# A graph network on one core: edge scores in units of four, and the block products of the value sum one piece to a step

### Which function is being tuned?

```python
qkv = (h @ Wqkv + bqkv).reshape(n, 3, H, DH)          # H = 8 heads, DH = 32
scores = jnp.einsum('ehd,ehd->eh', q[src], k[dst])    # per edge: the score stage
...
he = (v[src] * sa[:, :, None]).reshape(-1, D)         # the value stage from here on
agg = jax.ops.segment_sum(he, dst, num_segments=n)
x = triplet_h + agg
y = layernorm(x, ln_res_g, ln_res_b)
y = jax.nn.gelu(y @ W_in + b_in, approximate=False) @ W_out + b_out
return x + y
...
slice_weights = jax.nn.softmax((x_mid @ W_slice + b_slice) / temp, axis=-1)
slice_token = jnp.einsum('bhnc,bhng->bhgc', fx_mid, slice_weights)
```

### What was edited?

In the score stage the loops are unrolled into 208 units of four steps. The one-hot rows are made by one `tensor_scalar` per step, into sixteen slots, two units ahead; two steps share a bank, and one multiplication covers two steps; the reduction of a unit comes between the two multiplications of the next. In the value stage three blocks instead of two are in flight. The pieces of TensorE's block products are put on other places, the two slice products in parts, so that each of the 17 steps of a round has at most one piece; the down product goes to the free half of another bank. VectorE only makes the divisors of the slice softmax; the division itself is eight scaled copies on ScalarE. The one-hot chunks of VectorE move from places 6 and 15 to 8 and 12. In the first part of the diff the removed lines are those of `edge_scores` above and are left out.

```diff
@@ -1357,85 +1357,88 @@
-    NU = STEPS // 4
-    psT = [m.ps[4], m.ps[5]]
+    U = 4
+    NU = (ETILES + NT - 1) // U
+    psT = m.ps[4:6]
+    slot = lambda st: m.rows[:, st % (4 * U), :]
...
         @block.scalar
         def _(s):
+            for u in range(NU):
                 s.wait_ge(turned, u + 1)
+                if u >= 2:
+                    s.wait_ge(keys, 2 * (u - 1))
+                s.activation(oht[:, u % 2].rearrange("p k e -> p (k e)"), psT[u % 2][:, :], ACT.Copy).then_inc(turn_out, 1)
         @block.gpsimd
         def _(g):
+            for st in range(NU * U):
+                if st >= BATCH:
+                    g.wait_ge(mult, (st - BATCH) // 2 + 1)
                 g.indirect_dma_start(g8[:, st % BATCH, :], None, m.qt,
                                      bass.IndirectOffsetOnAxis(ap=m.TSI[:, st:st + 1], axis=0)).then_inc(landed[st % BATCH], 16)
...
         @block.tensor
         def _(pe):
+            def turn(u):
+                pe.wait_ge(onehot, U * (u + 1))
+                if u >= 2:
+                    pe.wait_ge(turn_out, u - 1)
+                for k in range(U):
+                    mm = pe.transpose(psT[u % 2][:, k * P:(k + 1) * P], slot(U * u + k), m.ident[:, :])
+                mm.then_inc(turned, 1)
+
+            turn(0)
+            for u in range(NU):
+                if u + 1 < NU:
+                    turn(u + 1)
+                win = window_values(nc, m.win[0:1, U * u:U * u + U], mybir.EngineType.PE)
                 pe.wait_ge(turn_out, u + 1)
+                for j in range(2):
+                    p = 2 * u + j
+                    if p >= 4:
+                        pe.wait_ge(mult, p - 3)
+                    for k in range(2):
+                        mm = pe.matmul(m.ps[p % 4][:, k * D:(k + 1) * D], oht[:, u % 2, 2 * j + k, :], at(m.AGG3, win[2 * j + k])[:, 0:D],
+                                       start=True, stop=True)
+                    mm.then_inc(keys, 1)
 
         @block.vector
         def _(v):
+            def columns(u):
+                if u >= 4:
+                    v.wait_ge(turned, u - 3)
+                for st in range(U * u, U * u + U):
+                    v.tensor_scalar(slot(st), m.iota[:, :], m.TDR[:, st:st + 1], None, ALU.is_equal).then_inc(onehot, 1)
+
+            def multiply(p):
+                u, st = p // 2, 2 * p
+                v.wait_ge(keys, p + 1)
+                for i in range(2):
+                    v.wait_ge(landed[(st + i) % BATCH], 16 * ((st + i) // BATCH + 1))
+                if u >= 2:
+                    v.wait_ge(reduced, u - 1)
+                v.tensor_tensor(pr[:, u % 2, 2 * (p % 2):2 * (p % 2) + 2, :].rearrange("p k d -> p (k d)"), m.ps[p % 4][:, :],
+                                m.G[:, st % BATCH * D:(st % BATCH + 2) * D], ALU.mult).then_inc(mult, 1)
+
+            def reduce(u):
+                v.wait_ge(mult, 2 * u + 2)
+                v.tensor_reduce(sc3[:, U * u:U * u + U, :].rearrange("p s h -> p (s h)"),
+                                pr[:, u % 2].rearrange("p k (h e) -> p (k h) e", h=H), AX, ALU.add).then_inc(reduced, 1)
+
+            columns(0)
+            columns(1)
+            for u in range(NU):
+                if u + 2 < NU:
+                    columns(u + 2)
+                multiply(2 * u)
+                if u:
+                    reduce(u - 1)
+                multiply(2 * u + 1)
+            reduce(NU - 1)
...
-    END = (NT + 2) * SPI
+    END = NT * SPI + 46
 
     def places(st):
 
-        return [(st // SPI - 1 - j, st % SPI + j * SPI) for j in range(2) if 0 <= st // SPI - 1 - j < NT]
+        return [(st // SPI - 1 - j, st % SPI + j * SPI) for j in range(3) if 0 <= st // SPI - 1 - j < NT]
...
-                    if u == 9:
+                    if u == 4:
                         a.wait_ge(turned1, i + 1)
...
-                    if u in (12, 14):
-                        h = u // 2 - 6
+                    if u in (8, 10):
+                        h = u // 2 - 4
...
-                    if u == 21:
+                    if u == 19:
...
+                    if u == 21:
                         a.wait_ge(norm2, i + 1)
...
-                    if u == 24:
+                    if u == 23:
...
-                    if u == 26:
+                    if u == 34:
...
-                    if u == 28:
+                    if u == 39:
...
                         for h in range(H):
                             a.activation(lg3[:, h, :], psB[:, h * G:(h + 1) * G], ACT.Exp, bias=s_.mx[:, h:h + 1]).then_inc(exp_out, 1)
+                    if u == 41:
+                        a.wait_ge(divisor, i + 1)
+                        if i >= 2:
+                            a.wait_ge(w_out[i % 2], 16 * (i // 2))
+                            a.wait_ge(tok, i - 1)
+                        for h in range(H):
+                            a.activation(e.wst[:, i % 2, h * G:(h + 1) * G], lg3[:, h, :], ACT.Copy, scale=s_.sm[:, h:h + 1]).then_inc(made, 1)
...
-                v.tensor_tensor(e.x3[:, k, :], psA[:, 0:D], e.xb[:, k, :], ALU.add).then_inc(y_read, 1)
+                v.tensor_tensor(e.x3[:, k, :], psT[:, D:2 * D], e.xb[:, k, :], ALU.add).then_inc(y_read, 1)
...
-            def weights(i, t):
-                k = i % 2
+            def divisors(i, t):
                 v.wait_ge(exp_out, H * (i + 1))
+                if i:
+                    v.wait_ge(made, H * i)
                 v.tensor_reduce(s_.sm, lg3, AX, ALU.add).then_inc(quot, 1)
-                v.wait_ge(quot, 3 * i + 1)
+                v.wait_ge(quot, 2 * i + 1)
                 v.reciprocal(s_.sm, s_.sm).then_inc(quot, 1)
-                v.wait_ge(quot, 3 * i + 2)
-                v.tensor_scalar(s_.sm, s_.sm, col(m.valid, t), None, ALU.mult).then_inc(quot, 1)
-                v.wait_ge(quot, 3 * i + 3)
-                if i >= 2:
-                    v.wait_ge(w_out[k], 16 * (i // 2))
-                    v.wait_ge(tok, i - 1)
-                v.tensor_tensor(e.wst[:, k, :].rearrange("p (h g) -> p h g", h=H), lg3,
-                                s_.sm.unsqueeze(2).broadcast_to([P, H, G]), ALU.mult).then_inc(made, 1)
+                v.wait_ge(quot, 2 * i + 2)
+                v.tensor_scalar(s_.sm, s_.sm, col(m.valid, t), None, ALU.mult).then_inc(divisor, 1)
...
-                    if r in (6, 6 + QUEUE):
-                        c = st // SPI * 2 + (r > 6) + 1
+                    if r in (8, 12):
+                        c = st // SPI * 2 + (r > 8) + 1
...
                 for i, u in places(st):
                     if u == 1:
                         scales(i, 0, mv1, rs1, nm1, sd1, dev1, norm1)
+                    if u == 18:
+                        joined(i)
                     if u == 20:
-                        joined(i)
-                    if u == 22:
                         scales(i, 1, mv2, rs2, nm2, sd2, dev2, norm2)
-                    if u == 28:
+                    if u == 37:
                         shift(i)
-                    if u == 30:
-                        weights(i, home[i])
+                    if u == 40:
+                        divisors(i, home[i])
...
                 for i, u in reversed(places(st)):
-                    if u == 9:
+                    if u == 3:
                         pe.wait_ge(zed1, i + 1)
                         if i:
-                            pe.wait_ge(turn2_read, i)
+                            pe.wait_ge(turn2_read, i - 1)
+                            pe.wait_ge(y_read, i)
...
-                    if u in (11, 12, 13, 14):
-                        h = (u - 11) // 2
-                        if u == 11:
+                    if u in (6, 7, 8, 9):
...
                             pe.wait_ge(turn1_read, 2 * i + 2)
+                            if i >= 2:
+                                pe.wait_ge(fx_out, i - 1)
                             if i:
-                                pe.wait_ge(fx_out, i)
-                        if u == 13 and i:
-                            pe.wait_ge(exp_out, H * i)
-                        for f in (2 * (u - 11), 2 * (u - 11) + 1):
+                                pe.wait_ge(gelu, F * i - 4)
+                        if u == 8:
+                            if i >= 2:
+                                pe.wait_ge(exp_out, H * (i - 1))
+                            if i:
+                                pe.wait_ge(gelu, F * i)
+                        for f in (2 * (u - 6), 2 * (u - 6) + 1):
...
-                    if u in (15, 16, 17, 18):
-                        if u == 15:
-                            pe.wait_ge(gelu, F * i + 4)
-                            pe.matmul(psA[:, 0:D], m.ones[0:1, :], e.b2, start=True, stop=False)
-                        for f in (2 * (u - 15), 2 * (u - 15) + 1):
+                    if u in (11, 12, 13, 14):
+                        if u == 11:
+                            if i:
+                                pe.wait_ge(y_read, i)
+                                pe.wait_ge(turn2_read, i)
```

(101 more changed lines are left out.)

### What does the profiler show before the change?

One profiled execution on the slowest core, in us unless ns is written; L12 is line 12 of the kernel. 1 busy time (PEld: TensorE's weight loads), 2 busy tenths in 40 slices (PEclk: granted clock), 3 DMA queues, 4 the chain that ended last, 5 costly groups with the idle time before them and its releaser, 6 DMA issues. The chain is left out here.

```text
span 6731.6 us, 73759 instructions
## 1 busy us (share of the span) xinstructions
PE 5163.5 (77%) x18824; PEld 3314.9 (49%) x18825; DVE 3696.5 (55%) x8481; ACT 2036.4 (30%) x4626; POOL 3415.2 (51%) x3404
## 2 busy tenths in 40 slices
PE   0499999999998888887547666666058888888876
PEld 0244445555554666666424444444035555555545
DVE  2522215555554666666476666666566666666642
ACT  0133335555553333333212111111013333333331
POOL 0000007777775766666304777777145555555520
PEclk9999999999999888888778888888568888888879
DMA  4233346666664333333333333333333333333314
GB/s 135 80 149 150 147 165 182 194 192 195 191 195 156 104 101 101 101 102 102 66 106 113 98 98 98 99 98 99 41 88 92 93 92 91 94 92 92 94 51 147
DMA packets 354334, 788.39 MB, mean 117 GB/s; under 512 B 85798, under 2 KB 179010, under 8 KB 353602
## 3 DMA queue, kind: packets, MB, share of 16 engines
q0 software_dynamic: 160960, 438.39, 23.4%
q1 hardware_dynamic: 193026, 345.99, 15.2%
HBM read 513.71 MB, written 270.39 MB: 116 GB/s over the span
## 5 line engine op out<-in xcount | busy, mean ns | idle before, releaser
L673 POOL DMA_INDIRECT G<-hrel,TCI x1666 | 1640.9, 985 | 1514.2 <-POOLq L569 870.1
L724 DVE TENSOR_TENSOR R<-bank,R 128x257 f32 (+2 forms) x2498 | 1064.0, 426 | 1168.8 <-PE bank L716 350.9
L551 PE MATMUL bank<-R,SC 128*128 128x512 f32 x3136 | 1432.7, 595 | 4.1 <-ACT SC L801 2.1
L1654 POOL DMA_INDIRECT G<-vt,TSI x832 | 891.4, 1071 | 836.8 <-DVE GS L1727 431.0
L1388 POOL DMA_INDIRECT G<-qt,TSI x832 | 855.1, 1028 | 552.5 <-DVEq L1422 299.2
L551 PEld LDWEIGHTS bank<-R,SC 128*128 128x128 f32 x3136 | 589.2, 190 | 567.0 <-issue 525.1
L1856 PE MATMUL bank<-GS,OH 128*128 128x264 f32 x1664 | 624.4, 478 | 207.1 <-DVE R L724 194.8
L1406 PE MATMUL bank<-R,GS 128*128 x1664 | 624.1, 498 | 177.3 <-DVE R L1433 162.4
L1088 PE MATMUL bank<-G,OH 128*128 128x256 f32 x1666 | 557.3, 449 | 240.7 <-DVE R L724 215.7
L1433 DVE TENSOR_TENSOR R<-bank,G 128x256 f32<-128x256 f32 x832 | 341.5, 421 | 384.9 <-DMA G<-qt,TSI 295.4
L1406 PEld LDWEIGHTS bank<-R,GS 128*128 128x128 f32 x1664 | 345.3, 237 | 403.7 <-issue 368.7
(11 more groups left out here) (396 smaller groups left out, 6519.0 us busy)
## 6 DMA issues: line engine op xcount, KB each, us to landing
hrel<-SC SPq DMA_DIRECT2D x392, 512.0 KB, 2.8
G<-hrel,TCI POOLq DMA_INDIRECT x1666, 2.8
G<-qt,TSI POOLq DMA_INDIRECT x832, 2.8
G<-vt,TSI POOLq DMA_INDIRECT x832, 2.8
x<-R SPq DMA_DIRECT2D x2, 6272.0 KB, 20.0
R<-x SPq DMA_DIRECT2D x98, 128.0 KB, 2.8
wsl<-R SPq DMA_DIRECT2D x49, 256.0 KB, 2.1
R<-wsl SPq DMA_DIRECT2D x49, 256.0 KB, 2.8
```

What stands on the lines that cost most here:

```text
L551: last = pe.matmul(bank[:, :], ht[:, k, c, :], wt[:, c, 2 * p:2 * p + 2, :].rearrange("p r o -> p (r o)"), start=(c == 0), stop=(c == 1))
L673: g.indirect_dma_start(m.G[:, (s % BATCH) * D:(s % BATCH + 1) * D], None, rows, bass.IndirectOffsetOnAxis(ap=m.TCI[:, s:s + 1], axis=0)).t ...
L724: v.tensor_tensor(acc, banks[s % len(banks)][:, 0:width], acc, ALU.add).then_inc(added, 1)
L1654: g.indirect_dma_start(g8[:, st % BATCH, :], None, m.vt, bass.IndirectOffsetOnAxis(ap=m.TSI[:, st:st + 1], axis=0)).then_inc(landed[st % B ...
```

### How fast was the old version?

| | us |
|---|---|
| median of 3 runs (lowest to highest) | 6739.22 (6739.0 to 6742.94) |
| the profiled execution: time, and its span | 6733.46, 6731.6 |
| score stage: first to last start of its gathers | 3602.7 to 4710.1 |
| value stage: first to last start of its gathers | 4929.9 to 6462.9 |
| busy in 3700 to 4700 (scores): PE, DVE, ACT, POOL | 677.17, 627.90, 111.93, 771.54 |
| busy in 5000 to 6000 (values): PE, DVE, ACT, POOL | 839.34, 662.96, 369.11, 580.37 |
| one one-hot of 128 x 1024 (L1126), started at 4000.31 | 1.22 |
| the gather (L1388) that started at 4000.74, under it | 1.60 |
| mean exponential of 128 x 64 on ACT (L1717) | 0.330 |

### What was expected?

It took GpSimd's gathers to pace the scores, and GpSimd, VectorE and TensorE to pace each other in the values, none full. Sum: 6739 - 63 (scores) - 156 (values) = 6520 us, range 6430 to 6640.

### Faster or slower?

Run time went down by 2.8%.

The kernel after takes 6553.9 us (6549.95 to 6555.94), the one before in the same runs 6741.1 us: a ratio of 0.9721 with an interval of 0.9704 to 0.9738. The first to the last gather of the score stage take 1042.2 us instead of 1107.4 (65 less), those of the value stage 1413.2 instead of 1533.0 (120 less); together 185 of the 187 us.

What follows compares the result with a forecast made beforehand.

Steps and rivals of the forecast that it cites:

- Scores: Score stage: one-hot rows made per step shorten GpSimd's mean gather from 1.029 to 0.953 us; 63 us less over 832 steps.
- room for the extra instructions: Score stage: VectorE's about 4.1 us a unit of four stays below the 5.0 us of four gathers, off the path.
- Values: Value stage: less waiting between engines, with the division moved off VectorE, brings back 150 to 160 us; 156 in the sum.
- one piece to a step: Value stage: leaves the three banks enough lead against VectorE's waits for TensorE's sums, 0.32 us a step before.
- The 60%: Value stage: share expected back of the 266 us that 832 steps would wait; 150 to 160 us, division included.
- The division of the slice softmax: Value stage: moving it takes 0.69 us a block, 34 us, off VectorE.
- The way to the other side: Value stage: early transposes and eight divisions lengthen ScalarE's queue; 127 us lost, about 6803 us; slower 0.08.

### Why the time was right, and the step on the value stage wrong

The forecast was 6520 us, in a range of 6430 to 6640; measured were 6554 us, 187 less than before.

- **Scores, forecast 63 us less, measured 65: right, and shown both ways.** The cause is the form of the one-hot. Made for eight steps by one 128 x 1024 tensor_tensor of 1.22 us, it holds up the gather that GpSimd starts meanwhile. In the kernel before, 104 of the 832 gathers started so and took 1.59 us in the mean instead of 0.95, which is 67 us. With only this form put back into the changed kernel the stage lost 88 us; with only this form changed in the old kernel it won 67 us (1107.4 to 1040.1) and the kernel 1.0%. VectorE had room for the extra instructions, as forecast: a unit of four steps costs it 3.7 us and its gathers 5.0, and it went on waiting for landings, 315 us of the stretch from 3650 to 4600 us.
- **Values, forecast 156 us less, measured 120: the size was 36 us too high and the mechanism was wrong.** The forecast said that one piece to a step leaves the three banks a lead, so that 60% of VectorE's 266 us of waiting for sums come back. That wait fell by 43 us (252 to 209). With the two slice products whole again, each still alone in its step, the kernel was no slower (6544 us). The 60% was a guess; that it lay near what came back in another way is luck.
- **The main cause in the values, as the traces show it: TensorE's block products stand in other steps of the round of 17.** The same products took 1182 us of TensorE's time instead of 1263, at a granted clock of 0.89 instead of 0.85, and it stood idle for 231 us instead of 270; together that is the 120. Steps 9 to 16 are full of TensorE's work in both kernels (busy for 15.9 of 16.4 us, then 11.3 of 11.4), so they became 5.1 us shorter when work left them. Steps 0 to 8, where VectorE has its quotient, statistics and window values (5.4 us for step 0 alone), had room: they took 2.9 us of work more and grew by 2.6 us.
- **The clock moved with the work.** Before, TensorE had, apart from sums, only one pair of transposes in steps 2 to 8; its granted clock was 0.50 to 0.87 there, and the first slice product met the half clock at step 9 (median 1.06 us for what takes 0.59). After, the slice products run in steps 15 to 0 at full clock (median 0.59 us; the first one takes 90 us in all instead of 136). The half clock is not gone: steps 3 to 7 have 0.57 to 0.75, and the first products of the feed-forward half, which now run from step 4 on, take 230 us instead of 194.
- **The gain hangs on how the two halves of a block stand to each other.** With the slice half alone (slice products, softmax, tokens) 12 places later in the old kernel, it was 22 us slower, although TensorE's busy time fell to 1208 us and its clock rose to 0.88: it stood idle for 339 us. With the slice half four places earlier in the changed kernel, beside the down product, it was 320 us slower: VectorE's wait for the sums rose from 209 to 545 us, TensorE was busy for 1.3 of 6.7 us at steps 0 and 1, and ScalarE had a fourth table load in each block. That fits the forecast's view that crowded steps cost waits for sums, but the half clock of that run (next point) is not separated from it, and of the old kernel's 252 us only 43 came back. A third block in flight with all steps as before gave nothing (0.13% slower). Whether the feed-forward half's new places alone make the gain stays open, as no run moved them alone.
- **The clock is a cause, not only a sign, in the old kernel.** Idle products in its steps 2 to 6, 151 us of them, made it 0.54% faster (36 us), with the slice product at a median of 0.59 us. "TensorE: Matmul & The Clock Gate" of the Trainium skill (Part 1) says that a gate halves the array's clock by how busy it has been; the trace agrees: in the kernel with the slice half four places earlier, 0.50 to 0.53 in steps 1 to 6, after TensorE was busy for 1.3 of 6.7 us. How the 120 us of the changed kernel divide between the clock and the waits stays open.
- **The division of the slice softmax, forecast 34 us, measured 22.** Put back on VectorE alone, it costs 0.74 us at step 7, of which 0.5 us a round remain.
- **The way to the other side came true only in a small part.** The forecast feared that the first transposes, right behind ScalarE's square root and scaling, and the eight divisions ahead of Gelu would cost 2.6 us a block, 127 us. TensorE, which waited for nothing ahead of these transposes before, now stood idle for 43 us there (4830 to 6220 us), until the scaling was done. Ahead of the products that read Gelu's results only 7 us of its weight loads' idle time are put down to ScalarE.

### What carries over to other kernels?

Where several engines pace each other, write down for one period what each has to do in each step, and look for the steps that one engine fills: here TensorE was busy for 15.9 of 16.4 us in steps 9 to 16, and with work moved from there to the steps around VectorE's longest chain the round became 2.5 us shorter. Look at the clock of the steps with little work too: the product behind them took 1.06 us instead of 0.59. Splitting the two slice products into halves was worth nothing here. And an instruction on one engine can cost more than its row says, if it holds up another: compare an operation's mean with its median (1.029 and 0.947 us for the gather before), and look at what lies over the long ones.

### What was not expected of the hardware?

A gather that starts under a VectorE tensor_tensor of 128 x 1024 with both inputs in SBUF ends about 0.82 us after that instruction has ended, however long it began before (4002.34 after 4001.53 in the kernel before, 4006.46 after 4005.64 with the batch put back). Of the 104 gathers of the score stage that started so in the kernel before, none ended sooner than 0.81 us and none later than 0.95 us after it. "SBUF — State Buffer" of the Trainium skill (Who interferes with whom) says that a VectorE instruction with two SBUF inputs contends with a GpSimd instruction that reads SBUF, and that the order of issue decides which of them is held. The trace agrees for the gather, which is held when it starts second. The other way round nothing is seen: 102 of the 104 one-hots of the kernel before started while a gather was running, at the median 0.82 us after its start, and each took 1.21 to 1.22 us, as the other two. The Trainium skill also names tensor_scalar there among those that can contend, under conditions on its operands; here hardly any of that is seen: 197 gathers of the changed kernel started under a one-hot made by tensor_scalar, and took 0.949 us at the median and at most 1.028. In the value stage the cost is still there: the 69 gathers of the changed kernel that started under the weighing of four steps, a tensor_tensor of the same size, took 1.46 us at the median.
